# Decoder layer on 8 cores: value projections moved into the front, maxima spread evenly, w_dq loaded alone, and one third part of K moved to VectorE

## The chip, the cores and the metric

The kernel runs on all 8 cores of one Trainium2 chip. Each core computes one sequence of the batch of 8 and nothing crosses between cores. The time is that of the slowest core, in microseconds (us) on the device, as the median of several runs.

Five engines work side by side: TensorE (PE; its weight loads are shown as PEld), VectorE (DVE), ScalarE (ACT), GpSimd (POOL) and SyncE (SP), which here only issues DMAs. Each has its own list of instructions, in a fixed order, and waits on semaphores written by hand.

## The reference

x is 8 x 512 x 256, the context is 8 x 512 x 256, 16 heads of 16.

```python
# 1. linear attention (elu+1 feature maps), projection, residual, layernorm
q = elu(x @ Wq + bq) + 1;  k, v = split((x @ Wd + bd) @ Wu + bu);  k = elu(k) + 1
out = (q @ (k.T v)) / (q . sum(k) + 1e-6)
x = layernorm(x + out @ Wo + bo)
# 2. softmax cross attention on the context, projection, residual, layernorm
q = x @ Wq2.T + bq2;  k = ctx @ Wk2.T + bk2;  v = ctx @ Wv2.T + bv2
x = layernorm(x + softmax(q k.T / 4) v @ Wo2.T + bo2)
# 3. four experts that share Wi and Wo and differ by a rank 4 term, top 2 by a softmax gate
h_e = relu(x @ Wi.T + (x @ A_e.T) @ B_e.T)
x = layernorm(x + sum_e w_e * (h_e @ Wo.T))
```

## The kernel before

The program of one core has three stages.

**The front** (from 0 to about 36 us). `w_d` and `w_q` lie side by side in one tile `w_dq`, which ScalarE's queue loads in two chunks of 128 rows (160 KB each), `w_dq_in[0]` and `w_dq_in[1]`. SyncE's queue loads the two chunks of `xT`, then `w_u`, `ctxT`, `w_k2`, `rows`, `x`, `w_v2`, `w_o`, `w_q2` and three smaller ones, without a wait. TensorE starts with `keep_warm(7, 7)`: seven products of zeros with nobody reading them. Then the **first product**, `x @ Wd`, in two `project_half` calls (L1033), one for each chunk of `w_dq` and `xT`; then `x @ Wq` (L1027), the product with `w_u` (L1062), the linear attention (L1071, L1081), its projection (L1041) and the first layernorm. Between these stand the products of the context with `w_k2`. `x1` is the output of the first layernorm; `x1T` its transpose.

K and Q of the cross attention are split into three bf16 parts each (high, middle, low), so that six products of 16 rows stacked to 96 (`ROWS`) give scores of nearly full precision. `K_high` writes the high part on ACT (L614), `K_rest` the remainder `kf` on DVE (L777), then the middle part and the low part follow (for chunk 0 on ACT, L592, and on POOL, L484). `stack_K` and `stack_Q` on SyncE copy those parts to the stacked tiles `KS` and `QS` by 42 DMAs, in the order high, middle, low; SyncE waits on `khi_ready`, `kmid_ready`, `klo_ready` in turn. Six DMAs of `lora_k` and the load of `w_i` and `w_out` (1 MB each) stand behind them in SyncE's list.

**The attention** (36 to about 99 us). Heads are in groups g of 4, each in two halves. For each of 64 tiles (16 heads x 4 blocks of 128 queries) TensorE computes scores once to find the maxima (`max_scores`, L1177) and DVE reduces them (L820) in a ring of three PSUM banks. When 8 tiles of a half group are done, the negated maxima are split in three parts (`split_max`, on DVE for the first and last half group, on POOL for the others), transposed by TensorE into three more rows (`max_rows`, L1187, "rows" for short) and copied to `QS` by ACT (L592). Then the scores are computed again, transposed, with the maxima taken off: `scores(p)`, L1204, for 32 **pairs** p (each one block of 128 keys for two heads); ACT takes the exponential of a pair (L668) and `values(u)` (L1216) multiplies by V, from pair 6 on (`VALUES_LAG`).

How many tiles of maxima stand in which pair is set by a table, `MAX_STEP`; 12 tiles (`MAX_LEAD`) come ahead of pair 0. Rows of half group k stand behind tile 8(k+1)+3, the first ones behind tile 9, the last (k=7) behind pair `LAST_ROWS`. V is projected in `project_V(kt)` (L1114), one of its four blocks in each of the pairs 0 to 3, all through one PSUM bank (`OB`), so each waits for ACT's copy of the one before (`V_taken`); POOL adds the bias (`V_bias`, L534). Pairs 4 and 5 have two `keep_warm` products each.

POOL's list in this stretch is in order too: `split_max(3)`, then the first piece of `w_i` split in two (L553 and L555, needing `w_i` in), then `split_max(4)`, and so on.

**The experts** (99 us to the end) are not touched.

Of the kernel before, what the change touches and what calls it, by code (L numbers as in the profile page):

```python
# [48 lines left out]
MAX_LEAD = 12  # L49
MAX_STEP = (3,) * 4 + (2,) * 28  # L50
LAST_ROWS = 25

# [17 lines left out]
def decoder_layer(nc, d):  # L70
# [28 lines left out]
    with ExitStack() as ctx:  # L99
# [3 lines left out]
        def sem(name):  # L103
            return ctx.enter_context(nc.semaphore(name))
# [153 lines left out]
        x1T_done, x1T_act, x1T_dve, x1b_ready = sem("x1T_done"), sem("x1T_act"), sem("x1T_dve"), sem("x1b_ready")  # L258
        V_done, V_taken, V_ready = sem("V_done"), sem("V_taken"), sem("V_ready")
        K_done, khi_ready = sem("K_done"), sem("khi_ready")  # L260
        kr_ready, kmid_ready, klo_ready = sem("kr_ready"), sem("kmid_ready"), sem("klo_ready")
# [97 lines left out]
        def _(sp):  # L359
            def load(dst, src, signal):  # L360
                sp.dma_start(dst, src).then_inc(signal, 16)
# [4 lines left out]
            for c in range(C):  # L366
                load(xT[:, c, :], xT_v[:, c, :], xT_in[c])
            load(w_u[:, :], d["attn_Wu"], w_u_in)
            load(ctxT[:, :, :], c_v, ctxT_in)
            load(w_k2[:, :, :], by_chunk("xattn_WkT"), w_k2_in)  # L370
# [60 lines left out]
        def _(pool):  # L431
# [50 lines left out]
            step(nc.gpsimd.memset(half[:, :], -0.5))  # L482
            pool.wait_ge(kmid_ready, 1)
            nc.gpsimd.tensor_tensor(k_part[2][:, 0, :], kf[:, 0, :], k_part[1][:, 0, :], ALU.subtract).then_inc(klo_ready, 1)  # L484
            rsqrt_var(0, 0)
# [13 lines left out]
            pool.wait_ge(qlo_ready, 2)  # L499
            add_bias(x1b, x1, bo2_row, x1b_ready)  # L500
            c = C - 1
            pool.wait_ge(nm_split, 1)
# [27 lines left out]

            def V_bias(kt):
                pool.wait_ge(V_taken, kt + 1)
                values = V[:, kt, :, 0:DH]
                nc.gpsimd.tensor_tensor(values, values, bv_row.rearrange("p (h d) -> p h d", d=DH), ALU.add)\  # L534
                    .then_inc(V_ready, 1)

            V_bias(0)
            split_max(1)
            for kt in range(1, KT):
                V_bias(kt)  # L540
            split_max(2)
# [37 lines left out]
        def _(act):  # L579
# [40 lines left out]
            copy(attT[:, 0, tokens(1)], ps[:, HALF_BANK[1], tokens(0)]).then_inc(attT_act, 1)  # L620
            K_high(0)
            act.wait_ge(kr_ready, 1)
            copy(k_part[1][:, 0, :], kf[:, 0, :]).then_inc(kmid_ready, 1)
# [29 lines left out]
            for h in range(2):  # L653
                Q_high(0, h, tokens(h), h + 1)
            pick_copy(0)
            pick_copy(1)
            Q_high(1, OB, slice(0, T), 3)
            nc.scalar.activation(q2[:, 1, :], ps[:, OB, :], ACT.Identity, bias=b_q2[:, 1:2]).then_inc(q2_ready, 1)
            pick_copy(2)
            pick_copy(3)  # L660
            rows_copy(0)
            for p in range(PAIRS):
                g, i, kt = place(p)
                u = KT * g + kt
                if u >= PROBS:
                    act.wait_ge(pv_done, u - PROBS + 1)
                act.wait_ge(sc_done, p + 1)
                nc.scalar.activation(prob[:, u % PROBS, 2 * i:2 * i + 2, :], ps[:, SC[p % 2]:SC[p % 2] + 2, :], ACT.Exp,  # L668
                                     scale=SCALE).then_inc(exp_done, 1)
                for n, k in ROWS_AFTER_TILE.items():  # L670
                    if k and p == pair_of(n):
                        rows_copy(k)
                if p < KT:
                    act.wait_ge(V_done, p + 1)
                    copy(V[:, p, :, 0:DH], ps[:, OB, 0:D].rearrange("p (h d) -> p h d", d=DH)).then_inc(V_taken, 1)

# [47 lines left out]
        def _(dve):  # L724
# [298 lines left out]
        def _(pe):  # L1023
# [86 lines left out]
            def project_V(kt):  # L1110
                if kt:
                    pe.wait_ge(V_taken, kt)
                for c in range(C):
                    last = nc.tensor.matmul(ps[:, OB, 0:D], ctxT[:, c, chunk(kt)],  # L1114
                                            w_v2[:, c, :], start=(c == 0), stop=(c == C - 1))
                last.then_inc(V_done, 1)
# [6 lines left out]

            keep_warm(3, 4)
            for j in range(NT // 2):
# [147 lines left out]
            maxima(2, 4)  # L1273
            pe.wait_ge(pick_ready, 1)
            project_half(OB, w_q2, x1T, chunk(1), 0, Q_done)
            maxima(4, 6)
            project_half(OB, w_q2, x1T, chunk(1), 1, Q_done)
            maxima(6, 8)
            pick_head(2)
            keep_warm(2, 1)  # L1280
            maxima(8, 9)
            max_scores(9)
            pick_head(3)
            keep_warm(2, 2)
            max_rows(0)
            maxima(10, MAX_LEAD)
            pe.wait_ge(pick_ready, GH)
            for p in range(PAIRS):
                scores(p)
                maxima(*MAX_TILES[p][0:2])  # L1290
                if p == 0:
                    pe.wait_ge(w_v2_in, 16)
                    pe.wait_ge(q2_ready, 1)
                if p < KT:
# [198 lines left out]
```

## Time and profile before

| | |
|---|---|
| median of 3 runs | 149.44 us (148.1, 149.44, 150.07) |
| the profiled execution | 147.25 us |
| its span, slowest core (core 2) | 145.3 us; the 8 cores 143.0 to 145.3 |
| busy: PE / DVE / ACT / POOL | 130.8 / 99.3 / 72.5 / 64.7 us |
| chain that ended last, by engine | PE 71%, DVE 14%, ACT 4%, DMA 4% |

A span runs from the first to the last instruction of a core; the execution's time is some 2 us more. All times of the rows are us from the start of the span. A matmul of f32 counts as two instructions in the profile ("x2"). The ends of matmuls are modelled, so the starts say more.

### The profile page before, as it was taken

The numbers are of one execution on the slowest core, as the hardware profiler recorded it, in microseconds if no ns is written. First come the engines' busy times: TensorE is split into PE (matmuls) and PEld (weight loads), VectorE is DVE, ScalarE is ACT, GpSimd is POOL, SyncE is SP. The second block draws the span as 40 slices with busy tenths as digits, with TensorE's granted clock in tenths as the row PEclk, the third lists the DMA queues.
The fourth block names the chain that finished last, engine by engine and source line by source line (L and its number), as shares of the span: only waits on it lengthen the run. The fifth ranks groups of instructions, "written<-read, shape, count | busy, mean of one in ns | idle before, by whom it ended". The sixth has DMA issues, their size and how long they took to land.

```text
span 145.3 us, 2164 instructions; the slowest of 8 cores (143.0 to 145.3 us)
## 1 busy us (share of the span) xinstructions
PE 130.8 (90%) x748; PEld 70.8 (49%) x748; DVE 99.3 (68%) x228; ACT 72.5 (50%) x105; POOL 64.7 (45%) x103
## 2 busy tenths in 40 slices
PE   6599999988988999999999999999979989999900
PEld 2034486655434564232333323324739964799900
DVE  2003766976996978779897984493561848999882
ACT  3016604174166778786868787672154016663030
POOL 6899950544734636154851600000047000999230
PEclk9959999999999999999999999999999999999985
DMA  4799600133223322691000000000000000000003
GB/s 117 206 274 283 180 0 0 51 100 108 103 99 107 106 95 56 170 373 37 0 5 0 0 0 0 0 5 0 0 0 5 2 0 0 0 0 5 0 0 144
DMA packets 8968, 9.55 MB, mean 66 GB/s; under 512 B 2237, under 2 KB 7613, under 8 KB 8958
## 3 DMA queue, kind: packets, MB, share of 16 engines
q1 hardware_dynamic: 8526, 9.09, 20.2%
q10 hardware_dynamic: 432, 0.33, 1.1%
q8 instruction: 6, 0.10, 0.3%
q14 instruction: 4, 0.03, 0.1%
HBM read 5.94 MB, written 0.52 MB: 45 GB/s over the span
## 4 chain that ended last, share of the span: by engine, by line
PE 71%; DVE 14%; ACT 4%; DMA 4%; issue 2%; POOL 2%; POOLq 1%; ACTq 0%; DVEq 0%
PE ps L1216 10%; PE ps L1177 10%; PE ps L1204 9%; PE ps L1347 8%; PE ps L1369 7%; DMA w_dq<-in_attn_Wdq 4%; PE ps L1187 3%; PE ps L1033 3%; DVE stats L732 3%; PE ps L1114 3%; PE ps L1027 2%; PE ps L1240 2%; PE ps L1359 2%; ACT QS L592 1%; PE ps L1071 1%
## 5 line engine op out<-in xcount | busy, mean ns | idle before, releaser
L820 DVE TENSOR_REDUCE nm<-ps 128x1 f32<-128x512 f32 x64 | 41.1, 687 | 7.8 <-PE ps L1177 7.8
L668 ACT ACTIVATE prob<-ps 128x1024 f32<-128x1024 f32 x32 | 32.1, 1023 | 10.9 <-PE ps L1204 10.8
L1177 PE MATMUL ps<-KS,QS 96*128 96x512 bf16 x64 | 21.5, 381 | 1.3 <-ACT QS L592 1.2
L1204 PE MATMUL ps<-QS,KS 99*128 99x512 bf16 x64 | 18.8, 380 | 0.7 <-ACT QS L592 0.7
L570 POOL TENSOR_TENSOR hid_part<-prob,hid_part 128x512 fp32r<-128x512 f32 x7 | 11.9, 1733 | 11.5 <-ACT hid_part L592 11.5
L1216 PE MATMUL ps<-prob,V 128*32 128x512 f32 x128 | 16.8, 604 | 0.0
L465 POOL TENSOR_TENSOR rstd<-vareps,half 128x2 f32<-128x2 f32 x4 | 2.8, 696 | 26.2 <-DVE vareps L738 26.1
L1177 PEld LDWEIGHTS ps<-KS,QS 96*128 96x128 bf16 x64 | 6.0, 96 | 16.7 <-DVE nm L820 10.4
L1369 PE MATMUL ps<-w_out_part,hid_part 128*128 128x256 f32 x96 | 12.5, 289 | 0.0
L1347 PE MATMUL ps<-x2T_part,w_i_part 128*128 128x256 f32 (+1 forms) x72 | 12.5, 327 | 0.0
L1369 PEld LDWEIGHTS ps<-w_out_part,hid_part 128*128 128x128 f32 x96 | 12.0, 189 | 0.3
L592 ACT ACTIVATE QS<-ps 3x1024 bf16<-3x1024 bf16 (+1 forms) x11 | 9.5, 862 | 4.5 <-PE ps L1141 2.2
L1048 PE MATMUL ps<-warm 128*128 128x512 bf16 x32 | 9.9, 434 | 1.2 <-DVE warm L725 1.2
L1347 PEld LDWEIGHTS ps<-x2T_part,w_i_part 128*128 128x128 f32 x72 | 10.2, 190 | 1.2 <-issue 0.2
L754 DVE SCALAR_TENSOR_TENSOR qT<-qexp,qT 128x512 f32<-128x512 f32 x2 | 1.6, 808 | 11.3 <-ACT qexp L597 11.3
L1204 PEld LDWEIGHTS ps<-QS,KS 99*128 99x128 bf16 x64 | 5.5, 98 | 7.2 <-issue 3.0
L999 DVE TENSOR_TENSOR prob<-prob,O 128x512 f32<-128x512 f32 x8 | 7.8, 971 | 0.3
L455 POOL MEMSET KS<- 3x8192 bf16 x1 | 6.9, 6920 | 0.1
L592 ACT ACTIVATE hid_part<-prob 128x512 fp32r<-128x512 f32 x7 | 4.4, 633 | 4.9 <-PE ps L1369 3.1
L523 POOL CAST nm_part<-nm 128x8 bf16<-128x8 f32 x6 | 1.2, 192 | 12.2 <-DVE nm L820 12.2
L592 ACT ACTIVATE attT<-ps 128x512 f32<-128x512 f32 (+1 forms) x6 | 2.9, 490 | 7.1 <-PE ps L1091 5.3
L1048 PEld LDWEIGHTS ps<-warm 128*128 128x128 bf16 x32 | 3.3, 107 | 5.5 <-issue 1.9
(192 smaller groups left out, 217.7 us busy)
## 6 DMA issues: line engine op xcount, KB each, us to landing
KS<-k_part SPq DMA_DIRECT2D x24, 64.0 KB, 2.6
QS<-q_part SPq DMA_DIRECT2D x18, 64.0 KB, 2.6
w_i<-in_ffn_WiT SPq DMA_DIRECT2D x1, 1024.0 KB, 6.4
w_out<-in_ffn_WoT SPq DMA_DIRECT2D x1, 1024.0 KB, 8.9
xT<-in_xT SPq DMA_DIRECT2D x2, 256.0 KB, 4.7
ctxT<-in_ctxT SPq DMA_DIRECT2D x1, 512.0 KB, 8.0
x<-in_x SPq DMA_DIRECT2D x1, 512.0 KB, 11.4
out<-x SPq DMA_DIRECT2D x2, 256.0 KB, 2.1
```

Source lines behind the costliest of these rows:

```text
L455: step(nc.gpsimd.memset(KS[ROWS:MROWS, :, :], 1.0))
L570: nc.gpsimd.tensor_tensor(hid_part[1][:, f % HID, :], hid[:, f, :], hid_part[0][:, f % HID, :].bitcast(F32), ALU.subtract).then_inc(hid_lo, 1)
L592: return nc.scalar.activation(dst, src, ACT.Copy)
L668: nc.scalar.activation(prob[:, u % PROBS, 2 * i:2 * i + 2, :], ps[:, SC[p % 2]:SC[p % 2] + 2, :], ACT.Exp, scale=SCALE).then_inc(exp_done, 1)
L820: nc.vector.reduce_max(nm[:, g % 2, t, j:j + 1], ps[:, RING_BANK["max", n], :], AX_X, negate=True)\
L999: nc.vector.tensor_tensor(hid[:, f, :], hid[:, f, :], t2[:, f % 2, :], ALU.add).then_inc(h_ready, 1)
L1048: nc.tensor.matmul(ps[:, bank, :], warm[:, 0:P], warm[:, :], start=True, stop=True)
L1177: nc.tensor.matmul(ps[:, bank, :], QS[0:ROWS, slot(g, j), chunk(t)], KS[0:ROWS, slot(g, j), :], start=True, stop=True).then_inc(mx_done, 1)
L1204: last = nc.tensor.matmul(ps[:, SC[p % 2] + a, :], KS[0:MROWS, head, chunk(kt)], QS[0:MROWS, head, :], start=True, stop=True)
L1216: last = nc.tensor.matmul(ps[32 * j:32 * j + 32, VALUE_BANK[g], :], V[:, kt, GH * g + j, :], prob[:, u % PROBS, j, :], start=(kt == 0), st ...
L1347: nc.tensor.matmul(ps[:, f % Z, ts], w_i_part[w][:, c * F + f * P:c * F + (f + 1) * P], x2T_part[a][:, c, ts], start=(n == 0 and c == 0 an ...
L1369: last = nc.tensor.matmul(ps[:, Z + j // 2, (j % 2) * D:(j % 2 + 1) * D], hid_part[a][:, f % HID, chunk(j)], w_out_part[w][:, f * D:(f + 1 ...
```

## The change

1. SyncE waits for the second chunk of `w_dq` before it issues `ctxT` and the nine loads behind it.
2. The seven opening `keep_warm` products become nine, and six more stand between the two chunks of the first product.
3. `project_V(0)` replaces the four `keep_warm` products ahead of the transposes of `x1`; `project_V(1)` stands behind the first product of picks for the second half of the tokens, ahead of tile 0. Blocks 2 and 3 stay in pairs 0 and 1. Two blocks share a bank (`V_BANK`), and ACT copies two at a time.
4. `MAX_STEP` is 2 for every pair (it was 3 for the first four); the last rows stand behind pair 26, not 25. Pairs 3, 4 and 5 have one `keep_warm` product each, pair 2 none.
5. Ahead of pair 0, heads 2 and 3 are picked earlier and the two halves of Q's second chunk later; two groups of `keep_warm` (one and two products) go.
6. For K's chunk 0, ACT copies the whole of K (`kf`, new wait `k2_ready`), POOL takes off the high part, ACT rounds to the middle one, and DVE takes the low one behind both halves of the layernorm's statistics. Before, DVE made the remainder and POOL the low part.

```diff
-MAX_STEP = (3,) * 4 + (2,) * 28
-LAST_ROWS = 25
+MAX_STEP = (2,) * 32
+LAST_ROWS = 26
...
+            sp.wait_ge(w_dq_in[C - 1], 16)
             load(ctxT[:, :, :], c_v, ctxT_in)
...
-            pool.wait_ge(kmid_ready, 1)
-            nc.gpsimd.tensor_tensor(k_part[2][:, 0, :], kf[:, 0, :], k_part[1][:, 0, :], ALU.subtract).then_inc(klo_ready, 1)
+            pool.wait_ge(k2_ready, 1)
+            nc.gpsimd.tensor_tensor(kf[:, 0, :], kf[:, 0, :], k_part[0][:, 0, :], ALU.subtract).then_inc(kr_ready, 1)
...
+            V_bias(0)
+            V_bias(1)
+
             c = C - 1
             pool.wait_ge(nm_split, 1)
...
-            V_bias(0)
             split_max(1)
-            for kt in range(1, KT):
-                V_bias(kt)
+            V_bias(2)
+            V_bias(3)
             split_max(2)
...
             K_high(0)
+            nc.scalar.activation(kf[:, 0, :], ps[:, K_BANK[0], :], ACT.Identity, bias=b_k2[:, 0:1]).then_inc(k2_ready, 1)
...
-            pick_copy(0)
-            pick_copy(1)
+            for m in range(GH):
+                pick_copy(m)
+            V_copy(0)
             Q_high(1, OB, slice(0, T), 3)
+            rows_copy(0)
             nc.scalar.activation(q2[:, 1, :], ps[:, OB, :], ACT.Identity, bias=b_q2[:, 1:2]).then_inc(q2_ready, 1)
-            pick_copy(2)
-            pick_copy(3)
-            rows_copy(0)
...
-            K_rest(0)
             dve.wait_ge(xb_ready, 1)
...
+            dve.wait_ge(kmid_ready, 1)
+            nc.vector.tensor_tensor(k_part[2][:, 0, :], kf[:, 0, :], k_part[1][:, 0, :], ALU.subtract).then_inc(klo_ready, 1)
             dve.wait_ge(rstd_ready[0], 2)
...
-            keep_warm(7, 7)
+            keep_warm(7, 9)
             for c in range(C):
+                if c:
+                    keep_warm(7, 6)
...
-            keep_warm(3, 4)
+            pe.wait_ge(w_v2_in, 16)
+            pe.wait_ge(res_1, 2)
+            project_V(0)
...
             pick_halves(1, 0)
+            project_V(1)
             maxima(0, 1)
...
-                if p < KT:
-                    project_V(p)
+                if p < 2:
+                    project_V(2 + p)
                 elif p < VALUES_LAG:
-                    if p == KT:
-                        pe.wait_ge(V_taken, KT)
-                    keep_warm(OB, 2)
+                    if p == 3:
+                        pe.wait_ge(V_taken, 2)
+                    if p >= 3:
+                        keep_warm(OB, 1)
```

TensorE at the start of the program, before (L1048 are the warm products, L1033 the two chunks of the first product):

```order
L1048 MATMUL ps<-warm 128x512 [waits warm_ready]
L1048 MATMUL ps<-warm 128x512 x6
L1033 MATMUL ps<-xT,w_dq 64x512 [waits xT_in0,w_dq_in0]
L1033 MATMUL ps<-xT,w_dq 64x512 [waits xT_in1,w_dq_in1]
L1027 MATMUL ps<-xT,w_dq 128x512 x2
```

The same place in the changed kernel (L1058 warm, L1043 the first product):

```order
L1058 MATMUL ps<-warm 128x512 [waits warm_ready]
L1058 MATMUL ps<-warm 128x512 x8
L1043 MATMUL ps<-xT,w_dq 64x512 [waits xT_in0,w_dq_in0]
L1058 MATMUL ps<-warm 128x512 x6
L1043 MATMUL ps<-xT,w_dq 64x512 [waits xT_in1,w_dq_in1]
```

Two more warm products stand ahead of the first chunk, and six between the chunks, behind the first chunk's wait.

TensorE around pair 0, before: picks of head 3 (L1149), warm (L1048), rows (L1187), maxima (L1177), scores (L1204), V (L1114).

```order
L1149 MATMUL ps<-q_part,pick 96x512 x3
L1048 MATMUL ps<-warm 128x512 x2
L1187 MATMUL ps<-identb,nm_part 3x128 x8
L1177 MATMUL ps<-KS,QS 128x512 x2
L1204 MATMUL ps<-QS,KS 128x512 x2
L1177 MATMUL ps<-KS,QS 128x512 x2
L1114 MATMUL ps<-w_v,ctxT 128x256 x2
L1177 MATMUL ps<-KS,QS 128x512
L1204 MATMUL ps<-QS,KS 128x512 x2
L1177 MATMUL ps<-KS,QS 128x512 x2
```

And in the changed kernel, where picks are L1162, rows L1200, maxima L1190, scores L1217, V L1125:

```order
L1190 MATMUL ps<-KS,QS 128x512
L1043 MATMUL ps<-xT,w_q 128x512
L1190 MATMUL ps<-KS,QS 128x512 x2
L1043 MATMUL ps<-xT,w_q 128x512
L1190 MATMUL ps<-KS,QS 128x512
L1200 MATMUL ps<-identb,nm_part 3x128 x8
L1190 MATMUL ps<-KS,QS 128x512 x2
L1217 MATMUL ps<-QS,KS 128x512 x2
L1190 MATMUL ps<-KS,QS 128x512
L1125 MATMUL ps<-w_v,ctxT 128x256 x2
L1190 MATMUL ps<-KS,QS 128x512
L1217 MATMUL ps<-QS,KS 128x512 x2
```

The pick of head 3 and the warm products no longer stand ahead of the rows, half of Q's second chunk does, and each pair has one maxima product less.

VectorE at the end of the first layernorm's statistics, before (L809 is the x1 of the second half, L777 the remainder of K's chunk 1; chunk 0's stood ahead of the first L803):

```order
L735 BN_AGGR mv<-stats 128x2 [waits st_ready0]
L735 BN_AGGR mv<-stats 128x2
L738 TENSOR_SCALAR vareps<-mv 128x2 [waits mv_ready0]
L740 TENSOR_SCALAR nmean<-mv 128x2
L809 TENSOR_SCALAR x<-x,mv,rstd 128x256 [waits rstd_ready0]
L809 TENSOR_SCALAR x<-x,mv,rstd 128x256
L777 SCALAR_TENSOR_TENSOR kf<-ps,cols,k_part 128x512 [waits khi_ready]
```

And in the changed kernel, where L816 is the low part of K's chunk 0:

```order
L744 BN_AGGR mv<-stats 128x2
L747 TENSOR_SCALAR vareps<-mv 128x2 [waits mv_ready0]
L749 TENSOR_SCALAR nmean<-mv 128x2
L816 TENSOR_TENSOR k_part<-kf,k_part 128x512 [waits kmid_ready]
L819 TENSOR_SCALAR x<-x,mv,rstd 128x256 [waits rstd_ready0]
L819 TENSOR_SCALAR x<-x,mv,rstd 128x256
L786 SCALAR_TENSOR_TENSOR kf<-ps,cols,k_part 128x512 [waits khi_ready]
```

The low part stands behind the statistics, waits for the middle one, and is ahead of the x1 of the second half.

## Rows read from the trace of the kernel before

**Rows 1.** Spans and mean granted TensorE clock of two cores:

```profile
core 0: 143.5 us, clock 0.992
core 2: 145.3 us, clock 0.973
```

**Rows 2.** Stretches: core 2, busy time (count) of each engine, PEclk, DMA share, GB/s:

```profile
8.00:10.00 2.00, 2.00 (x3) 0.72 (x3) 0.00 (x0) 0.68 (x1) 2.00 (x1) 0.50 0.98 273
```

**Rows 3.** Timeline, TensorE of core 2 (start, us, instructions, idle before):

```profile
1.25 3.16 PE L1048 MATMUL ps<-warm 128*128 128x512 bf16 x7 [1.25 <-DVE warm L725]
7.26 1.58 PE L1033 MATMUL ps<-xT,w_dq 128*64 128x512 f32 x2 [1.55 <-DMA w_dq<-in_attn_Wdq]
...
11.73 3.60 PE L1062 MATMUL ps<-w_u,lat 65*128 65x512 f32 x8
```

**Rows 4.** Timeline, TensorE of core 0:

```profile
7.23 1.07 PE L1033 MATMUL ps<-xT,w_dq 128*64 128x512 f32 x2 [1.54 <-DMA w_dq<-in_attn_Wdq]
...
10.06 3.60 PE L1062 MATMUL ps<-w_u,lat 65*128 65x512 f32 x8
```

**Rows 5.** Timeline, TensorE of core 7:

```profile
5.47 1.97 PE L1033 MATMUL ps<-xT,w_dq 128*64 128x512 f32 x2 [1.05 <-DMA w_dq<-in_attn_Wdq]
```

**Rows 6.** Timeline, POOL, core 2, the bias add of x:

```profile
15.23 3.15 POOL L459 TENSOR_TENSOR x<-x,rows 128x256 f32<-128x256 f32 x4 [0.35 <-DMA x<-in_x]
```

**Rows 7.** Source line L749, DVE, core 2 (ns shortest/median/longest):

```profile
L749 DVE SCALAR_TENSOR_TENSOR kv<-kexp,kv x4: 414/512/699, 14.2 to 16.5; 128x256 f32<-128x256 f32 x4
```

**Rows 8.** Timeline, core 2, K's chunk 0 and the first layernorm:

```profile
25.28 0.75 DVE L777 SCALAR_TENSOR_TENSOR kf<-ps,cols,k_part 128x512 f32<-128x512 f32 x1 [0.57 <-ACT k_part L614]
...
26.84 1.16 POOL L484 TENSOR_TENSOR k_part<-kf,k_part 128x512 bf16<-128x512 f32 x1 [6.31 <-ACT k_part L592]
...
30.06 0.69 POOL L487 TENSOR_TENSOR rstd<-vareps,half 128x2 f32<-128x2 f32 x1 [0.89 <-DVE vareps L738]
...
30.79 0.79 DVE L809 TENSOR_SCALAR x<-x,mv,rstd 128x256 f32<-128x256 f32 x2 [0.74 <-POOL rstd L487]
```

**Rows 9.** Timeline, SyncE's queue, core 2:

```profile
25.27 12.54 SPq L384 DMA_DIRECT2D KS<-k_part  x18
...
57.07 0.51 SPq L361 DMA_DIRECT2D w_i<-in_ffn_WiT  x1
```

**Rows 10.** Timeline, POOL, core 2:

```profile
63.54 0.61 POOL L553 CAST w_i_part<-w_i 128x512 fp32r<-128x512 f32 x1 [1.38 <-DMA w_i<-in_ffn_WiT]
64.23 1.28 POOL L555 TENSOR_TENSOR w_i_part<-w_i,w_i_part 128x512 fp32r<-128x512 f32 x1
67.46 0.19 POOL L523 CAST nm_part<-nm 128x8 bf16<-128x8 f32 x1 [1.95 <-DVE nm L820]
```

**Rows 11.** Timeline, TensorE of core 2, tile 0:

```profile
36.08 0.38 PE L1177 MATMUL ps<-KS,QS 96*128 96x512 bf16 x1 [0.56 <-ACT QS L592]
```

**Rows 12.** Chain that ended last, in order of time (start, us, what), first pairs:

```profile
43.38 0.55 PE ps L1187 x8
...
45.12 0.59 PE ps L1204 x2
45.71 0.43 PE ps L1177 x2
46.15 0.86 PE ps L1114 x4
...
57.72 0.99 PE ps L1216 x8
```

**Rows 13.** The same chain, later pairs:

```profile
69.06 0.54 PE ps L1187 x8
...
73.32 0.43 PE ps L1204 x2
...
85.33 1.95 DVE nm L820 x3
...
88.30 0.61 PE ps L1187 x8
```

More of the change, by code:

```diff
@@ L259, in decoder_layer @@
         V_done, V_taken, V_ready = sem("V_done"), sem("V_taken"), sem("V_ready")
+        k2_ready = sem("k2_ready")
         K_done, khi_ready = sem("K_done"), sem("khi_ready")
@@ L296, in decoder_layer @@
         K_BANK = (0, 4)
+        V_BANK = (2, OB)
         HALF_BANK = (6, 7, 5)
@@ L500, in _, with V_bias @@
             add_bias(x1b, x1, bo2_row, x1b_ready)
+            def V_bias(kt):
+                pool.wait_ge(V_taken, kt // 2 + 1)
+                values = V[:, kt, :, 0:DH]
+                nc.gpsimd.tensor_tensor(values, values, bv_row.rearrange("p (h d) -> p h d", d=DH), ALU.add)\
+                    .then_inc(V_ready, 1)
+            V_bias(0)
+            V_bias(1)
             c = C - 1
@@ L529, in split_max @@
                 nc.gpsimd.tensor_tensor(low, whole, middle, ALU.subtract).then_inc(nm_pool, 1)
[L531 to L535, printed above, removed]
-            V_bias(0)
             split_max(1)
-            for kt in range(1, KT):
-                V_bias(kt)
+            V_bias(2)
+            V_bias(3)
             split_max(2)
@@ L654, in _, with V_copy @@
                 Q_high(0, h, tokens(h), h + 1)
-            pick_copy(0)
-            pick_copy(1)
+            def V_copy(m):
+                act.wait_ge(V_done, 2 * m + 2)
+                copy(V[:, 2 * m:2 * m + 2, :, 0:DH],
+                     ps[:, V_BANK[m], :].rearrange("p (k h d) -> p k h d", k=2, d=DH)).then_inc(V_taken, 1)
+            for m in range(GH):
+                pick_copy(m)
+            V_copy(0)
             Q_high(1, OB, slice(0, T), 3)
+            rows_copy(0)
             nc.scalar.activation(q2[:, 1, :], ps[:, OB, :], ACT.Identity, bias=b_q2[:, 1:2]).then_inc(q2_ready, 1)
-            pick_copy(2)
-            pick_copy(3)
-            rows_copy(0)
             for p in range(PAIRS):
@@ L672, in _ @@
                         rows_copy(k)
-                if p < KT:
-                    act.wait_ge(V_done, p + 1)
-                    copy(V[:, p, :, 0:DH], ps[:, OB, 0:D].rearrange("p (h d) -> p h d", d=DH)).then_inc(V_taken, 1)
+                if p == 1:
+                    V_copy(1)
             act.wait_ge(pv_done, UNITS)
@@ L1110, in project_V @@
             def project_V(kt):
-                if kt:
-                    pe.wait_ge(V_taken, kt)
+                bank, at = V_BANK[kt // 2], kt % 2 * D
                 for c in range(C):
-                    last = nc.tensor.matmul(ps[:, OB, 0:D], ctxT[:, c, chunk(kt)],
+                    last = nc.tensor.matmul(ps[:, bank, at:at + D], ctxT[:, c, chunk(kt)],
                                             w_v2[:, c, :], start=(c == 0), stop=(c == C - 1))
@@ L1273, in _ @@
             maxima(2, 4)
-            pe.wait_ge(pick_ready, 1)
+            pick_head(2)
+            maxima(4, 6)
+            pick_head(3)
+            maxima(6, 7)
             project_half(OB, w_q2, x1T, chunk(1), 0, Q_done)
-            maxima(4, 6)
+            maxima(7, 9)
             project_half(OB, w_q2, x1T, chunk(1), 1, Q_done)
[L1278 to L1281, printed above, removed]
             max_scores(9)
-            pick_head(3)
-            keep_warm(2, 2)
             max_rows(0)
@@ L1291, in _ @@
                 if p == 0:
-                    pe.wait_ge(w_v2_in, 16)
                     pe.wait_ge(q2_ready, 1)
-                if p < KT:
-                    project_V(p)
+                if p < 2:
+                    project_V(2 + p)
                 elif p < VALUES_LAG:
-                    if p == KT:
-                        pe.wait_ge(V_taken, KT)
-                    keep_warm(OB, 2)
+                    if p == 3:
+                        pe.wait_ge(V_taken, 2)
+                    if p >= 3:
+                        keep_warm(OB, 1)
                 elif p == VALUES_LAG:
```

## The prediction, made before the changed kernel ran

> **What bounds the kernel now.** I read the spans of the cores first. Cores 0 and 2 differ by 1.8 us [rows 1], and the lag is made early: on both the second chunk of the first product starts at 7.2 after some 1.55 us without work, yet the product with `w_u` follows at 10.06 on core 0 and at 11.73 on core 2 [rows 3, 4]. In between, core 2 was granted half its clock, 1.2 GHz (0.50 from 8 to 10 us) [rows 2]. From L1062 to the end both need about 133.5 us (143.5 less 10.06, 145.3 less 11.73), so a core's span is 133.5 plus the start of L1062, and the slowest core sets the time. Then the chain that ended last: from 45 us on it is nearly all TensorE, one product after the other, so there the list of TensorE is the bound. Its units, from neighbouring starts [rows 12]: a pair's scores 0.43, a tile's maxima 0.22 (a warm product has the same 512 columns: 0.22), one block of V 0.86, one values step 1.0, rows 0.55 and some 0.1 in front of them. Between 36 and 45 us ACT's copies, DVE's reductions and TensorE alternate.
>
> **The front: warm products and the held loads.** The seven opening products take 0.43 each, which is 512 columns at 1.2 GHz [rows 3]; two more carry TensorE from 4.4 to about 5.0. The first chunk then starts at 5.0, or where it lands later (5.47 on core 7 [rows 5]), takes 0.86 at 2.4 GHz, and six warm products of 0.22 take 1.3: the second chunk can't start before 5.0 + 2.15 = 7.15, or 7.6 on a core like 7. Core 0 shows what follows at full clock: 10.06 less 7.23 is 2.83 [rows 4]. So L1062 starts at 10.0 to 10.45 on all cores instead of up to 11.73, a gain of 1.3 for the slowest. This needs the second chunk in by 7.15. It was at 7.2 with ten loads behind it; holding those back can only help. The gain by the hold is itself capped by the six products.
>
> The hold costs time on the loads behind it. They start when `w_dq` is in. What must move by then (`xT`, `w_dq`, `w_u`, 962 KB) takes 3.5 us at 273 GB/s [rows 2], so I estimate 6.3; then the engines run empty until the next issue arrives. Against that, some of the held bytes had moved by 7.2 before. I put the later landings at 1.5 to 2.5 us. `x` was in at 15.2, now near 17.2; POOL's bias add takes 3.15 [rows 6], to 20.4, and DVE needs the sum near 26 less 1.3: 4 us of cover. The cover is gone only if the loads come 6 us later. The Trainium skill speaks against the hold: "DMA: Bandwidth & Descriptors", section "Rules for kernel authors", says to issue a DMA early and wait late, so that its fixed cost overlaps. By that rule the front would get longer by what the loads lose; the row on `x` [rows 6], with 4 us of cover behind it, says that 2 us cost nothing by themselves.
>
> They cost through POOL. On core 2 the bias add of `x` met DVE's `kv` products of two SBUF inputs: 414 ns alone, 699 under POOL [rows 7]. The add now falls on DVE's second `q_sum`, the same kind with twice the elements, which the attention of the first stage waits for: between 0 and 0.9 us (one whole POOL step of that add), nearest to the 0.3 of that row; core 2 paid part of it before, so I take 0.2. The Trainium skill, "SBUF — State Buffer", has the pair of ports that both engines use as an exclusive lock for a whole instruction; by that the worst case would be the whole 0.9 and the sum 0.7 worse. The row, 0.3 above its shortest, lies below that.
>
> **K's chunk 0.** DVE loses the 0.75 of L777 in front of the residual, which waits for the projection `w_o` at nearly the same moment: 0 to 0.05 gained, I take 0. POOL's 1.16 stays as another subtraction: it starts when ACT's new copy ends (high part at 25.2, as L777 shows, 0.7 more, 25.9) and ends at 27.1, 0.9 before its `rstd`. ACT's rounding, whose end released POOL at 26.8, moves 1.1 later and is read by DVE only at 30.05. DVE's low part, 0.75 like L777, starts at 30.05 and fits the 0.74 in which DVE waited for POOL's `rstd` (30.06 to 30.76) [rows 8]: 0 to 0.1, I take 0. **But SyncE waits for it.** Its list had no gap: 48 issues from 25.27 to 57.07, 0.66 each [rows 9]. The first low part went out as the sixth, at 28.6; it is now ready at 30.8. Everything behind is 2.25 later. For tile 16 (Q of chunk 0) I get a landing of 46.1 for a need at 48.1, for tile 32 57.4 for 59.3: no wait. The load of `w_i` is issued at 59.3.
>
> **V and the picks.** `project_V(0)` takes the place of four warm products (0.86 for 0.86): 0. `project_V(1)` is 0.86 where TensorE idled 0.56 ahead of tile 0 [rows 11]; with the wait for the last pick gone from the sum, tile 0 starts 0.1 to 0.3 later, I take 0.15. DVE's eight reductions take 4.9, so the split is done at 42.35; TensorE now has nothing in front of the rows (before, a pick and two warm products, five of 0.22) and starts them at 42.45 instead of 43.38. By my count ACT is done with Q's high part by 42.85 and free. Scores of pair 0: 45.12 less 0.9, 44.2 to 44.3. `q2` is now copied behind the rows, ends at 44.9, just as TensorE reaches the third block of V.
>
> **The pairs.** In TensorE's list from pair 0 to the end two blocks of V (1.73) and one warm product (0.22) are gone; everything else is only moved. Pairs 0 to 5 now hold 12 tiles, 6 scores, 2 V, 3 warm, one set of rows: 2.6 + 2.6 + 1.73 + 0.65 + 0.65 = 8.2, pair 6 at 52.5. DVE needs 14 tiles of 0.65 from 43.6 on, 52.7: it keeps up. From pair 6 on two pairs cost 2.85 (1.0 + 0.86 + 4 tiles and the gap behind values) and each fourth has rows, so the rows behind tile 43, now in pair 15, could start at 68.0. They can't: POOL's list has the first piece of `w_i` ahead of their split. It began at 63.54, 6.47 after the issue, and took 1.97 [rows 9, 10]; now 59.3 + 6.5 = 65.8 to 67.8, then the four steps of the split, 1.1, and rows at 69.05. **TensorE waits 1.0 us there.** Pair 16 follows after 0.55, 0.1 and the transposes of the output, 0.57: 70.25, where it was 73.32, 3.1 earlier [rows 13]. Four of the tiles that before were already done are still to come (4 x 0.22 = 0.9). At the last rows the reductions and the split took from 85.33 to 88.30 [rows 13] with 1.9 of TensorE's work beside them; now only pair 26's scores and values (1.43) do: 0.4 more. 3.1 less 0.9 less 0.4 is 1.8, which holds the 0.9 of pair 0. Without the wait it would be 2.65, since POOL and SyncE, not TensorE, then set nothing.
>
> **The sum.** Front 1.3 less 0.2, pairs 1.8: 2.9 of the profiled 147.25, so 144.35. The three timed runs lie 0.85 to 2.8 above that execution, the median 2.2. On core 2 only part of the front ran at half clock; all of the first product and of L1027 at 1.2 GHz would add another 1 to 2 us, and one such core sets the time. I put 0.5 of the difference on this and let it go too: 149.44 less 3.4 is **146.0**. Bounds of the sum: front 0 to 3, contention 0 to 0.9, pairs 1.3 (SyncE 0.5 later than I think) to 2.65.
>
> **Rivals.** (B) *No wait for POOL.* If `w_i` lands by 64.8, or TensorE reaches pair 15 only at 69, the split is ready, and the front gives 2 or more: 149.44 less 2.65 less 2.0, 144.8. Against it: SyncE's list had no slack anywhere. (C) *The front gives nothing in a timed run.* The first chunk lands late on some core (5.47 already), TensorE idles behind nine products as it did behind seven, and the slowest core starts L1062 as late as before: 149.44 less 1.7, 147.7. For it: the clock fell on one of two cores after equal pauses [rows 3, 4], so it is partly chance. (D) *The clock falls in the new wait, slower than before.* TensorE has fewer warm products around pair 5 and a wait of 1.0 at pair 15. A pause of 1.55 us was followed by half clock on core 2, and cost 1.7 [rows 2 to 4]. If `w_i` comes another 0.6 or more late, the wait reaches 1.6 and the pairs behind it, which TensorE bounds, run at 1.2 GHz: 1.7 for each such fall; with one at pair 15, one at the last rows and the 0.6, and no gain in the front, 149.44 less 1.8 plus 0.6 plus 3.4 is 151.6. Against it: 1.0 is well under 1.55, and core 0 kept its clock through 1.54. The Trainium skill has the same in "TensorE: Matmul & The Clock Gate", part 1: the slow state is the default and activity lifts it. (E) *The hold does nothing*, as `w_dq` shares its engines with `xT` anyway; the six warm products still bridge the pause, and the time is that of the forecast, so it is part of it.
>
> **How the numbers follow.** Forecast 0.45 (144.9 to 147.3), B 0.22 (143.8 to 145.2), C 0.25 (147 to 148.6), D 0.08 (149 to 152). The range leaves out D and the edges of B and C: 144.0 to 148.6. A measurement can tell some 2% from nothing, which is 146.45 here. Faster by over 2% is B and two thirds of the forecast, 0.52; within 2% the rest of it and C, and a small part of D, 0.43; slower 0.05.
>
> **What would show it.** The product with `w_u` starts at 10.0 to 10.5 on all cores with granted clock 1.00 from 6 to 12 us; cores within 1 us of each other. `x`'s add on POOL starts near 17. SyncE has a gap ahead of its first low part and issues `w_i` 2.25 later relative to the first K issue. Scores of pair 0 come 0.9 earlier in the same frame, 19.0 us after the first issue of K. TensorE waits for POOL about 1 us behind tile 43, and pair 16 starts 45 us after the first issue of K (48.05 before). Wrong it would be if the second chunk still comes after a pause at half clock, if tile 16 or 32 waits for a DMA, or if DVE falls behind in pairs 0 to 5.

## The result, and the profile after

The changed kernel took 152.5 us (151.5 to 152.6 in three runs) where the kernel before took 149.5 beside it on the same chip. The ratio is 1.030, with a 95% interval of 1.021 to 1.039; it counts only runs in which no group of cores was held back (a fourth one of the changed kernel took 167.2), so it is not 152.5 by 149.5, and it fits the two lowest executions of the kernel before, 147.25 and 148.1. It is slower by 3%. I had predicted 146.0, with a range to 148.6 and 0.05 on slower.

The spans by core first; [rows 1] had 143.5 and 145.3:

```profile
core 0: 150.5 us, clock 0.988
...
core 2: 149.0 us, clock 0.986
```

All cores lie between 148.8 and 150.5, and their mean granted clocks between 0.983 and 0.989, where they were 0.973 to 0.994 before. So it is neither one slow core nor, in the main, the clock. The product with `w_u` (L1074 now) starts at 11.32 on core 0 and 10.29 on core 2, and behind it come 139.2 and 138.7 us where I had 133.5. The front was not the trouble: something behind it costs 5 us.

The page's groups (line, engine, out<-in, count, then busy, mean ns, idle before and who ended it) name it. The group of `scores` before, then three groups of the changed kernel:

```profile
L1204 PE MATMUL ps<-QS,KS 99*128 99x512 bf16 x64 | 18.8, 380 | 0.7 <-ACT QS L592 0.7
```

```profile
L830 DVE TENSOR_REDUCE nm<-ps 128x1 f32<-128x512 f32 x64 | 40.7, 685 | 14.1 <-PE ps L1190 14.1
L678 ACT ACTIVATE prob<-ps 128x1024 f32<-128x1024 f32 x32 | 31.9, 1022 | 17.6 <-PE ps L1217 17.3
L1217 PE MATMUL ps<-QS,KS 99*128 99x512 bf16 x64 | 18.8, 380 | 6.7 <-ACT QS L597 6.7
```

TensorE now stands still 6.7 us ahead of `scores`, where it was 0.7, and each time it is ACT's copy of the rows that ends it. The timeline of TensorE and ACT on core 0 around pairs 7 and 8 shows one such place; it answers to the rows and scores of [rows 12, 13]; before, only pair 0 had such a wait, 0.66:

```profile
57.20 0.60 PE L1190 MATMUL ps<-KS,QS 96*128 96x512 bf16 x2
57.40 1.02 ACT L678 ACTIVATE prob<-ps 128x1024 f32<-128x1024 f32 x1 [0.94 <-PE ps L1217]
57.72 0.61 PE L1200 MATMUL ps<-identb,nm_part 128*3 128x128 bf16 x8
...
58.44 1.02 ACT L597 ACTIVATE QS<-ps 3x1024 bf16<-3x1024 bf16 x1
...
59.51 0.61 PE L1217 MATMUL ps<-QS,KS 99*128 99x512 bf16 x2 [1.18 <-ACT QS L597]
```

The rows (L1200) end at 58.3. ACT is in the exponential of pair 7 until 58.42, then copies them to `QS` until 59.46, and `scores(8)` needs that copy. Half group k serves pairs 4k to 4k+3. Its rows stand behind tile 8(k+1)+3. With 2 tiles in every pair this tile is the last one of pair 4k-1: the rows are now made directly ahead of the pair that needs them. With the old table they stood at least a pair further up (k = 1 in pair 2, k = 2 in pair 5, k = 3 in pair 9), and other pairs' work covered the copy. It happens six times: 1.11, 1.18, 1.24, 0.51, 1.24, 1.11, which is 6.4 us; the 0.51 is at pair 16, where the transposes of the output stand between. The last 0.3 is at pair 0. A smaller wait stands at the last rows, on core 0:

```profile
95.26 0.61 PE L1200 MATMUL ps<-identb,nm_part 128*3 128x128 bf16 x8 [0.71 <-DVE nm_part L852]
```

It is 0.71 on every core, where the kernel before had 0.17.

The front on core 0 answers to [rows 3] to [rows 5]:

```profile
1.25 4.02 PE L1058 MATMUL ps<-warm 128*128 128x512 bf16 x9 [1.25 <-DVE warm L734]
5.20 1.97 PE L1043 MATMUL ps<-xT,w_dq 128*64 128x512 f32 x2
7.10 1.47 PE L1058 MATMUL ps<-warm 128*128 128x512 bf16 x6
8.50 1.07 PE L1043 MATMUL ps<-xT,w_dq 128*64 128x512 f32 x2
...
11.32 3.60 PE L1074 MATMUL ps<-w_u,lat 65*128 65x512 f32 x8
```

No pause is left, but the first chunk ran at 1.2 GHz (1.97), and the six warm products behind it still took their turn. Two smaller things: DVE's new low part runs beside POOL's `rstd`, to which [rows 8] answer, and POOL's bias add of V beside DVE's split of the first maxima. The cast of the kernel before (core 2), then the changed kernel (core 0, timelines of DVE, POOL and PE):

```profile
41.40 0.17 DVE L833 CAST nm_part<-nm 128x8 bf16<-128x8 f32 x1
```

```profile
29.86 0.68 DVE L816 TENSOR_TENSOR k_part<-kf,k_part 128x512 bf16<-128x512 f32 x1
29.96 1.14 POOL L490 TENSOR_TENSOR rstd<-vareps,half 128x2 f32<-128x2 f32 x1 [0.90 <-DVE vareps L747]
...
31.60 0.81 PE L1103 MATMUL ps<-ident,x 128*128 128x128 f32 x4 [0.91 <-DVE x L819]
...
41.15 1.41 POOL L507 TENSOR_TENSOR V<-V,rows 128x256 f32<-128x256 f32 x2 [1.86 <-ACT V L597]
42.01 0.57 DVE L843 CAST nm_part<-nm 128x8 bf16<-128x8 f32 x1
...
43.34 0.61 PE L1200 MATMUL ps<-identb,nm_part 128*3 128x128 bf16 x8 [0.80 <-DVE nm_part L852]
```

`rstd` took 1.14 against 0.69 in [rows 8]; the cast 0.57 against 0.17. Each stands on the path to the next product of TensorE.

### The profile page after: what moved, and what is told of

The parts are those of the page before. It is cut to its first block, busy times and chain, and to the rows that moved or that the text cites. A ratio compares the mean times of both kernels' runs of the same rounds, so it can differ in the third digit from the quotient of the medians.

```text
span 150.5 us, 2160 instructions; the slowest of 8 cores (148.8 to 150.5 us)
## 1 busy us (share of the span) xinstructions
PE 130.5 (87%) x745; PEld 70.6 (47%) x748; DVE 99.3 (66%) x228; ACT 72.6 (48%) x104; POOL 65.0 (43%) x103
## 4 chain that ended last, share of the span: by engine, by line
PE 66%; DVE 18%; ACT 8%; issue 3%; POOL 2%; POOLq 0%; DVEq 0%; ACTq 0%
PE ps L1229 8%; PE ps L1358 8%; DVE nm L830 7%; PE ps L1217 7%; PE ps L1380 7%; PE ps L1190 6%; ACT QS L597 5%; PE ps L1058 4%; PE ps L1043 3%; DVE stats L741 3%; PE ps L1074 2%; PE ps L1200 2%; ACT prob L678 2%; PE ps L1125 2%; PE ps L1253 2%
## 5 line engine op out<-in xcount | busy, mean ns | idle before, releaser
L1217 PE MATMUL ps<-QS,KS 99*128 99x512 bf16 x64 | 18.8, 380 | 6.7 <-ACT QS L597 6.7
L1190 PE MATMUL ps<-KS,QS 96*128 96x512 bf16 x64 | 22.3, 382 | 0.2 <-DVE nm L830 0.2
L1190 PEld LDWEIGHTS ps<-KS,QS 96*128 96x128 bf16 x64 | 6.2, 97 | 15.8 <-DVE nm L830 9.6
L1217 PEld LDWEIGHTS ps<-QS,KS 99*128 99x128 bf16 x64 | 5.6, 98 | 13.1 <-ACT QS L597 7.5
L1058 PE MATMUL ps<-warm 128*128 128x512 bf16 x29 | 9.3, 458 | 1.4 <-DVE warm L734 1.2
L1058 PEld LDWEIGHTS ps<-warm 128*128 128x128 bf16 x32 | 3.4, 110 | 6.8 <-issue 3.5
```

Source lines behind the costliest of these rows:

```text
L1058: nc.tensor.matmul(ps[:, bank, :], warm[:, 0:P], warm[:, :], start=True, stop=True)
L1190: nc.tensor.matmul(ps[:, bank, :], QS[0:ROWS, slot(g, j), chunk(t)], KS[0:ROWS, slot(g, j), :], start=True, stop=True).then_inc(mx_done, 1)
L1217: last = nc.tensor.matmul(ps[:, SC[p % 2] + a, :], KS[0:MROWS, head, chunk(kt)], QS[0:MROWS, head, :], start=True, stop=True)
```

## Experiments

Each kernel was timed in turns with the kernel before on one chip; ratios are to that kernel, with 95% intervals. Its median was 147.9 to 148.1 us there; beside the change it had been 149.5. Three chips were used: one for a_table, b_table, a_lead14 and b_front, one for the four kernels from a_table_kold to a_table_pool_vbias, one for the three of best and b_pool. Between these groups only the ratios can be compared, and a chip's own effect on a ratio was not measured.

| kernel | median us | ratio |
|---|---|---|
| the change | 152.5 | 1.030 (1.021 to 1.039) |
| b_table: before, new table | 155.2 | 1.050 (1.045 to 1.055) |
| a_table: change, old table | 149.9 | 1.017 (1.011 to 1.022) |
| a_lead14: change, 14 tiles ahead | 148.9 | 1.008 (1.004 to 1.011) |
| b_front: before, new front | 147.8 | 0.998 (0.995 to 1.002) |
| a_table_kold: a_table, old K part | 147.4 | 0.992 (0.989 to 0.996) |
| a_table_pool: a_table, split 4 ahead of `w_i` | 146.4 | 0.988 (0.985 to 0.991) |
| a_table_pool_kold: both | 146.5 | 0.986 (0.981 to 0.990) |
| a_table_pool_vbias: adds ahead of split 1 | 147.8 | 0.997 (0.994 to 1.000) |
| best: all three, adds behind split 1 | 145.5 | 0.984 (0.978 to 0.990) |
| best_92: best, two products between chunks | 144.7 | 0.979 (0.973 to 0.985) |
| best_nofront: best, old front | 145.9 | 0.985 (0.977 to 0.992) |
| b_pool: before, split 4 ahead of `w_i` | 148.4 | 1.004 (1.000 to 1.009) |

### The table, in both directions

**a_table**, on the changed kernel:

```diff
-MAX_STEP = (2,) * 32
-LAST_ROWS = 26
+MAX_STEP = (3,) * 4 + (2,) * 28
+LAST_ROWS = 25
```

> The changed kernel with the old table: MAX_STEP (3,)*4 + (2,)*28 and the last rows behind pair 25; all other parts of the change stay. Theory 1 (rows too close): with 2 tiles in each of the first pairs, rows of half group k come at the end of pair 4k-1, directly ahead of scores(4k), and TensorE waits there for ACT's copy, 1.11 to 1.25 us each in the changed kernel, 6.4 us in all with the 0.5 at pair 16. With the old table rows come two pairs earlier, these waits vanish, and the time falls from 152.5 by 4.5 to 6.5, to 146 to 148. Theory 2 (rival): the loss is in DVE and the two pairs more of maxima at the end, the waits only show slack; then the waits go but others appear on DVE, and the time stays over 150. Theory 3 (rival): the loss stems from the front and K's chunk 0; then 152 stays.

**b_table**, the reverse edit on the kernel before.

> The kernel before with the new table alone: MAX_STEP (2,)*32 and the last rows behind pair 26. Theory 1 expects the six waits of TensorE for ACT's copy of rows, 1.1 to 1.25 each, a little less in the first where a block of V stands in pair 3, so 153 to 156, slower by 3 to 4 per cent. Theory 2 expects the same sign but says nothing of the place. Theory 3 expects no difference from before, 149.5.

b_table alone is slower by 5%: its 155.2 lies in the range that theory 1 gave, its ratio above the 3 to 4% that stood beside it. Its trace has the same waits as the change (TensorE of core 5, two of the six):

```profile
52.49 0.61 PE L1204 MATMUL ps<-QS,KS 99*128 99x512 bf16 x2 [1.11 <-ACT QS L592]
...
59.83 0.61 PE L1204 MATMUL ps<-QS,KS 99*128 99x512 bf16 x2 [1.18 <-ACT QS L592]
```

Core 5 needs 107.2 us from pair 0 to the end (150.9 less 43.74), 7.0 more than the 100.2 of the kernel before; the six waits are 6.4 of it, and the last rows wait 0.71 instead of 0.17. So the table does it, whatever else is changed. In a_table the six waits are gone (0.3 left in the group of `scores`, at pair 0), but the time fell by only 1.3% where I expected some 4%. Cores 1 and 7 had the whole gain, at spans of 142.3. Cores 0, 2, 4 and 6 had another wait. Core 0, SyncE, POOL and TensorE:

```profile
58.23 0.51 SPq L363 DMA_DIRECT2D w_i<-in_ffn_WiT  x1
```

```profile
65.66 0.61 POOL L558 CAST w_i_part<-w_i 128x512 fp32r<-128x512 f32 x1 [6.41 <-DMA w_i<-in_ffn_WiT]
66.35 1.26 POOL L560 TENSOR_TENSOR w_i_part<-w_i,w_i_part 128x512 fp32r<-128x512 f32 x1
67.55 0.20 POOL L535 CAST nm_part<-nm 128x8 bf16<-128x8 f32 x1
...
68.37 0.20 POOL L541 TENSOR_TENSOR nm_part<-nm,nm_part 128x8 bf16<-128x8 f32 x1
```

```profile
68.72 0.93 PE L1200 MATMUL ps<-identb,nm_part 128*3 128x128 bf16 x8 [2.57 <-POOL nm_part L541]
69.58 1.04 PE L1217 MATMUL ps<-QS,KS 99*128 99x512 bf16 x2
...
70.97 1.67 PE L1229 MATMUL ps<-prob,V 128*32 128x512 f32 x8
```

This is the wait for `w_i` that the prediction had, at the place it had it, behind tile 43; it is 2.57 on core 0, 1.88 on core 2, 1.54 and 1.50 on cores 4 and 6, and none on the others. Landing took `w_i` 7.4 us on core 0, and 5.1 to 5.8 on the cores without the wait; it was 6.3 on the other three. And the clock fell behind it: `scores` took 1.04 for two products where it takes 0.60 elsewhere, and values 1.67 instead of 1.06. The stretches of core 0 (busy time and count of PE, PEld, DVE, ACT, POOL, then PEclk, DMA share, GB/s):

```profile
68.00:69.00 1.00, 0.28 (x4) 0.31 (x5) 0.00 (x0) 0.00 (x0) 0.85 (x4) 0.92 0.11 37
69.00:70.00 1.00, 1.00 (x9) 0.51 (x7) 0.00 (x0) 0.31 (x1) 0.92 (x2) 0.50 0.00 0
...
73.00:74.00 1.00, 1.00 (x6) 0.44 (x5) 0.99 (x2) 0.50 (x1) 0.00 (x0) 1.00 0.00 0
```

After 2.57 us of idling TensorE was granted 0.50, 1.2 GHz, until the clock rose between 72 and 73 us. Core 2 shows the same after 1.88; core 4 kept 1.00 after 1.54. From pair 0 to the end of the span core 0 took 102.5 and core 1 took 98.6: 3.9 more, 2.57 of waiting and 1.3 of half clock.

Not all of the slowest core's loss is this wait. Core 2 (147.7) needed 34.7 us from the product with `w_u` to the first scores where core 1 needed 33.3: its granted clock was 0.81 from 19 to 33 us, with TensorE busy. Some cores of most other traces in this section have such a stretch too, with the old front (b_pool, best_nofront) as with the new one; the profiles before and after the change have none. It is no part of the change, and it also burdens the kernel before in those sessions.

### More distance by another route

**a_lead14**, on the changed kernel:

```diff
-MAX_LEAD = 12
+MAX_LEAD = 14
-LAST_ROWS = 26
+LAST_ROWS = 25
```

> The changed kernel with 14 tiles of maxima ahead of pair 0 (MAX_LEAD 14), the last rows behind pair 25; still 2 tiles in each pair. Rows of half group k now stand at the end of pair 4k-2, with scores(4k-1) and two tiles, 0.87 us, between them and scores(4k). Theory 1: of each wait of 1.1 to 1.25 about 0.3 is left, pair 0 starts 0.4 to 0.9 later, since DVE must have reduced more, and the sum is 148 to 149.5. Theory 2: waits for DVE take their place, over 150.5. Theory 3: 152.

Within its range (1.008), and the group shows why: with two tiles ahead, rows come one pair earlier, and of the 6.7 only 0.5 is left, none of it put down to ACT's copy; I had expected 0.3 of each wait to stay.

```profile
L1217 PE MATMUL ps<-QS,KS 99*128 99x512 bf16 x64 | 18.9, 381 | 0.5
```

The distance, not the evenness, is what counts. What it still loses stands elsewhere (TensorE, core 4): POOL's late split, and the last rows. I take it that `LAST_ROWS` was set too early for these; no run moved it alone.

```profile
70.45 0.61 PE L1200 MATMUL ps<-identb,nm_part 128*3 128x128 bf16 x8 [1.14 <-POOL nm_part L541]
...
89.80 0.61 PE L1200 MATMUL ps<-identb,nm_part 128*3 128x128 bf16 x8 [1.33 <-DVE nm_part L852]
```

### POOL's list and K's chunk 0

**a_table_pool**, on a_table:

```diff
-                if i in (0, 1, 3, 4):
-                    split_max((3, 4, None, 5, 6)[i])
+                if i == 0:
+                    split_max(3)
+                if i in (0, 2, 4):
+                    split_max((4, None, 5, None, 6)[i])
```

> The changed kernel with the old table, and in POOL's list the split of half group 4 ahead of the first piece of w_i (order: split 3, split 4, two pieces, split 5, two pieces, split 6, one piece). With the old table alone the ratio to before was 1.0166, and TensorE waited at the rows behind tile 43 for POOL: 2.57, 1.88 and 1.54 us on cores 0, 2 and 4, nothing on cores 1 and 7, whose spans were 142.3. Theory 1b: this wait is the rest of the loss, since the slowest core has it; without it the ratio is 0.98 to 0.995 and the cores differ by no more than their fronts. Rival: the late w_i only moves the wait to the pieces at the end of the attention or to the experts, and the ratio stays at 1.01 or more.

**a_table_kold**, on a_table: the copy of `kf` on ACT and `k2_ready` go, `K_rest(0)` on DVE and the low part on POOL come back.

> The changed kernel with the old table and K's chunk 0 as before, POOL's list as in the change. SyncE issues w_i 1 to 2 us earlier than with the new K part. If the wait of TensorE for POOL at tile 43 is set by SyncE's late issue of w_i, it falls from 1.5 to 2.6 to 0.3 to 1.5, and the ratio from 1.017 to about 1.003. If it is set by how long w_i takes to land, it stays, and the ratio is 1.013.

**a_table_pool_kold** has both.

> As a_table_pool, with K's chunk 0 as in the kernel before: remainder by DVE ahead of the residual, low part by POOL, no copy of K by ACT. In the changed kernel DVE's low part (0.68) ran beside POOL's rstd, which took 1.14 instead of 0.69, and TensorE waited 0.91 for x1 instead of 0.47. Theory 5: K's part costs 0.4 to 0.5 us in front of tile 0, so the ratio falls by 0.003. Rival, as my prediction had it: it costs 0 to 0.1.

a_table_pool reached 0.988, against 1.017 for a_table on another chip: 2.8% from one reordering, by the ratios. Its rows behind tile 43 had no wait (core 0, POOL, then TensorE):

```profile
66.42 0.20 POOL L541 TENSOR_TENSOR nm_part<-nm,nm_part 128x8 bf16<-128x8 f32 x1
66.72 0.61 POOL L560 CAST w_i_part<-w_i 128x512 fp32r<-128x512 f32 x1
```

```profile
67.13 0.61 PE L1202 MATMUL ps<-identb,nm_part 128*3 128x128 bf16 x8
67.67 0.60 PE L1219 MATMUL ps<-QS,KS 99*128 99x512 bf16 x2
```

a_table_kold reached 0.992 without it, better than either theory had (1.003 and 1.013). No trace tells its wait, as its profiled execution took 443 us. With POOL's list mended, undoing K's part as well gives 0.986 instead of 0.988, less than the intervals can tell. So by the ratios K's part costs 2.4% with POOL's old list, and next to nothing with the new one. That SyncE's late issue of `w_i` makes the difference is the likely reading and is not shown: the 2.4% is a comparison of two chips, and the wait itself was not seen in a_table_kold. In front of tile 0 its price is seen in the rows: in a_table_pool_kold `rstd` took 0.69 again and TensorE waited 0.47 for `x1`, not 0.91.

**b_pool** is the same edit of POOL's list on the kernel before.

> The kernel before with only POOL's list changed: split 4 ahead of the first piece of w_i, as in the best version. In the kernel before TensorE did not wait for POOL there, so theory 1b expects the same time, ratio 0.997 to 1.003. If it comes out near 0.99, the gain of the best version is not from the change's own parts.

It gives 1.004 (1.000 to 1.009): the reordering brings nothing where nobody waits.

### The bias adds of V

**a_table_pool_vbias** moved the two adds behind the split of Q's second chunk, ahead of `split_max(1)`.

> As the one before, and V's first two bias adds on POOL stand behind the split of Q's second chunk instead of ahead of it. In the changed kernel POOL's add (41.15 to 42.56 on core 0) lies beside DVE's first cast of the maxima, which took 0.58 where it took 0.17 before, and rows wait 0.8 for that split. Theory 4: the two engines contend; apart, the cast takes 0.17 again and pair 0 starts 0.3 to 0.4 earlier, ratio 0.002 to 0.003 lower than without this. Rival: the cast is slow for another reason and stays 0.5.

The cast took 0.17 again and the first rows waited 0.40, as theory 4 has it, but the time went from 0.988 to 0.997. TensorE of core 2 shows what I had not looked at, the split queued behind the adds:

```profile
41.46 0.61 PE L1201 MATMUL ps<-identb,nm_part 128*3 128x128 bf16 x8 [0.40 <-DVE nm_part L853]
...
49.55 0.61 PE L1201 MATMUL ps<-identb,nm_part 128*3 128x128 bf16 x8 [1.36 <-POOL nm_part L540]
```

**best** is a_table_pool_kold with all four adds behind `split_max(1)`.

> The changed kernel with the old table, split 4 ahead of the first piece of w_i, K's chunk 0 as before, and all four bias adds of V on POOL behind the split of half group 1. The version with V's adds ahead of that split lost 1.36 us at the rows behind tile 19 (POOL's split came late) and won 0.4 at the first rows (wait 0.40 instead of 0.80). Theory 4 in its new form: behind the split they cost nothing there, and the first 0.4 stays: ratio 0.982 to 0.985, against 0.9855 without the move. Rival: the adds push split 2 late in turn and the ratio is 0.99.

Its only waits of rows are 0.40 at the first and 0.17 at the last, and the ratio is 0.984 (0.978 to 0.990). The difference to a_table_pool_kold is less than the intervals can tell; the 0.4 us shows in the rows alone.

### The front

**b_front** is the new front (hold, nine and six products) on the kernel before, **best_nofront** the old front in best.

> The kernel before with the front alone: SyncE waits for the second chunk of w_dq before ctxT, nine warm products, and six more between the chunks. My prediction counted 1.3 gained here less 0.2; so 148.0 to 148.8. Rival: in most executions the slowest core gains nothing, since a core whose first chunk lands late runs it at half clock (core 0 of the changed kernel started the product with w_u at 11.3), so 149.5, the same within 0.5.

> As best, without the hold of SyncE's loads and with seven warm products and none between the chunks, as in the kernel before. If the front gives nothing to the slowest core, as the front alone on the kernel before showed (ratio 0.998), this has the ratio of best within 0.003. If the front gives 1 us in this kernel, this is 0.007 higher.

0.998 (0.995 to 1.002), and 0.985 beside 0.984: the front is worth nothing measurable in either kernel. In b_front's trace the product with `w_u` starts between 9.85 and 11.39; before, between 9.37 and 11.73. Over all traces the old front has the later stragglers: 13.63 in b_table and 12.86 in best_nofront, where no core with the new front started after 11.40. So it seems to cap the worst case, in few executions; the ratios do not show it.

**best_92** cuts the six products to two:

```diff
-                    keep_warm(7, 6)
+                    keep_warm(7, 2)
```

> As best, with two warm products between the chunks of the first product instead of six. In the changed kernel and its variants the first chunk starts at 5.20 on most cores and takes 1.07 to 1.97 us by when the clock rises there; the six products behind it cost 1.3 us more although the second chunk of w_dq is in at about 7.2: the second chunk starts at 8.4 to 8.5 on the slow cores. Theory 6: the six products cost up to 0.87 on exactly those cores; with two the product with w_u starts at 10.5 at the latest, and the ratio is 0.978 to 0.981. Rival: TensorE pauses for the second chunk on the fast cores, their clock falls again, some core starts at 11.5 or later, and nothing is gained.

Ratio 0.979 (0.973 to 0.985), the fastest of all, 144.3 to 144.9 in its runs against 144.8 to 145.9 for best; the two intervals overlap. The product with `w_u` starts at 10.38 at the latest, where best has 11.32 on its slowest core. Core 0, whose first chunk again ran slowly:

```profile
5.20 1.67 PE L1042 MATMUL ps<-xT,w_dq 128*64 128x512 f32 x2
...
7.34 1.07 PE L1042 MATMUL ps<-xT,w_dq 128*64 128x512 f32 x2
...
10.17 3.60 PE L1073 MATMUL ps<-w_u,lat 65*128 65x512 f32 x8
```

## Why the prediction was wrong

**The step that failed** is in "The pairs": "two blocks of V (1.73) and one warm product (0.22) are gone; everything else is only moved." I counted TensorE's work and DVE's pace, and asked of the moved rows only who releases them (POOL's split), never who waits for them. The table moves rows of half group k to the end of pair 4k-1, the reader is `scores(4k)`, and between them stand the exponential of a pair and ACT's copy, 1.02 each. Their price is 6.4 us in the changed kernel, and b_table, with nothing else changed, has the same six waits and is 5% slower. The rows that would have shown it were in front of me: in [rows 12] the rows end at 43.93 and the scores start at 45.12, with 1.2 of maxima and waiting between them. At pair 16 the prediction even had the right order: "Pair 16 follows after 0.55, 0.1 and the transposes of the output, 0.57" puts the scores directly behind their rows and gives ACT's copy of 1.02 no time.

**The count of the pairs was otherwise right.** Behind the start of pair 0 the kernel before needs 100.2 us (145.3 less 45.12) on core 2. I had 0.9 less, or 1.75 without the wait for POOL. a_table_pool, which has no such waits, needs 98.5 on core 0 (143.3 less 44.78), 1.7 less. The changed kernel needs 105.4 (150.5 less 45.15); 6.9 more than 98.5. The six waits are 6.4 of it; the last rows, which wait 0.71 where a_table_pool has 0.17, are the other 0.5. For the last rows I had put 0.4.

**The wait for POOL behind tile 43** was right in its place and cause and too small: 1.0 predicted, 1.5 to 2.6 measured on the cores that had it in a_table. SyncE's issue was as late as I had it: `w_i` went out 33.8 us after the first issue of K in the mean of a_table's eight cores, 31.6 before, which is 2.1 later, and I had 2.25. But I had worked from one core. The four that waited issued it 34.5 to 35.6 after K's first, and it landed 6.3 to 7.4 us later. The changed kernel itself never had this wait: on core 0 TensorE came to these rows at 73.1, long after the piece was done (POOL had begun it at 64.7). Rival B was thus beside the point, though not for its own reason.

**Rival D** had the right sign for a mechanism that the changed kernel does not show: six waits of up to 1.24 left its clock at 0.988. The mechanism is real: in a_table the clock fell after waits of 1.88 and 2.57 us, both beyond the 1.55 that I had from the front, and cost 1.3 us where I put 1.7. It needed the wait that the slower table hid. For the slower outcome I had only this one mechanism, at 0.08, while the missed one came on every core.

**Ahead of pair 0** I had 0.9 gained from `w_u` to the first scores; measured 33.2 to 33.8 us against 33.4 to 33.7, nothing. K's chunk 0, "0 to 0.1, I take 0", cost 0.44: the low part does fit into DVE's wait for `rstd`, as I said, but that wait is for POOL, and POOL is slower while DVE works beside it (1.14 for 0.69). The bias add of V, which I never looked at, cost 0.4 in the same way. The experiments took both away and the time from `w_u` to the scores fell to 32.3 to 32.6 on cores 4 and 5 of best: then the 0.9 is there. The Trainium skill, "SBUF — State Buffer", section "Who interferes with whom", has the second of the two engines wait until the first one's instruction ends. The rows agree roughly: DVE's low part ended at 30.54, and POOL's `rstd`, at work since 29.96, ended at 31.10, which is 0.56 after that, a little less than its 0.69; the cast that DVE began at 42.01 ended when POOL's add did, at 42.6. I had applied the rule to the bias add of `x` alone.

**The front**: 1.3 predicted, 0.4 found in the changed kernel for the slowest core (11.32 for 11.73) and 0.2% or less in the times. I let the first chunk run at 2.4 GHz from 5.0 on. It took 1.07 only on some cores and up to 1.97 on others, and the six products, sized for the fast cores, came on top on the slow ones: 5.20, 1.90, 1.40. This is rival C, and it held. The hold of the loads cost nothing that shows, as the cover of `x` in [rows 6] said, but there was no run with the hold alone: a cost of it and a gain by the warm products could hide each other.

## What to carry to other kernels

Of everything that a table or a list moves, ask both who releases it and who reads it, and how far away the reader now stands; the shortest distance in the list sets the price, not the average load. A gain in one engine's list arrives only if the next engine in line (here POOL behind a DMA) is early enough, so the same edit can be worth 2.4% or nothing by what stands behind it, as the ratios suggest here. Small work put into an idle gap is not free if the gap is a wait for an engine that it slows down.

## What the runs showed of the hardware

- TensorE's granted clock stayed at 1.00 through waits of 1.11 to 1.54 us in the attention and fell to 0.50 after 1.88 and 2.57 us, which cost 1.3 us on core 0 beside the wait itself (a_table).
- The first rise of the clock comes at another time on each core: after the same nine warm products the first chunk took 1.07 to 1.97 us.
- The granted clock was also 0.81 for up to 15 us in the first stage, with TensorE busy nearly throughout, on two neighbouring cores at a time or more (a_table, b_pool, b_front, best); on core 2 of a_table this cost some 1.4 us.
- A cast of 128x8 on DVE took 0.57 instead of 0.17 us, and a 128x2 operation on POOL 1.14 instead of 0.69, when the other engine worked beside it.
- The same 1 MB load (`w_i`) landed 6.3 to 7.4 us after its issue on the even cores and 5.1 to 5.8 on the odd ones in a_table's execution, and just the four even cores waited for it.
